# Five stages of a hybrid network on one core: depthwise sums, level sums, Mamba's residual, the router's search and the experts' normalisation

### Which function is being tuned?

```python
# L0: a quantized depthwise 3x3 convolution, RangeBN and relu, pointwise convolution, RangeBN and relu
h = conv_general_dilated(quant_measure(x), quantize_ste(dw_w), padding=1, groups=64) + qb
h = relu(range_bn(h, ...))          # needs the mean of the quantized levels of h over images and pixels
h = relu(range_bn(qconv2d(h, pw_w), ...))
x = h
# L1: group norm, selective scan with 128 channels and 16 states, residual
x = x + mamba(group_norm(x))
t = tokens(x)                       # 3136 tokens of 64 channels for each image
t = t + linear_attention(layer_norm(t))
# L2: a router picks the kk = 1567 tokens of largest weight in each image
weights = xn @ wr + br
sel = top_k(weights, kk)
t = t + scatter(gelu(xn[sel] @ w1 + b1) @ w2 + b2, times weights[sel])
t = t + window_attention(layer_norm(t))
# L3: 8 experts of hidden width 128 over every token, two of them weighted by a softmax gate
xn = (t - mean(t)) / sqrt(var(t) + 1e-5)
probs = softmax(xn @ gate_w + gate_b); cw = top2(probs)
t = t + sum(cw[e] * (gelu(xn @ W1[e] + b1[e]) @ W2[e] + b2[e]) for e in range(8))
```

### What was edited?

- Depthwise: the bias moves into `dw_edge`; ScalarE's scaling into `tt` and VectorE's add become one VectorE instruction that reads PSUM.
- Level sums (run twice): unrolled, three load buffers in place of two, levels written straight into `keep`, no drain for each pair.
- Mamba: `xres` has two halves of 64 partitions, used in turn by the images; the copy for image b+1 is issued in chunk 4 of image b, not after the store of image b.
- Router's search: four copies of the weights on 128 partitions test three thresholds at once, 16 passes of two bits in place of 32 of one; a matmul sums the flags of an image.
- Experts: the variance is summed by a matmul with a picking matrix into 2 x 14 rows of 224 in PSUM (28 of 64 rows used), where the logarithm and exponential are taken; the result is stored to DRAM and read back to 128 x 3136 (`rs_rows`). VectorE's copies of the mean are gone. Scaling comes four slots later, and so do gates and router chain.

```diff
 # depthwise
+                s.on(v.tensor_scalar(rows[:, :, :], rows[:, :, :], S.qw[:, 9:10], None, ALU.add))
...
-                        a.activation(tt[:, c % NB, :], pI[c % NB][:, 0:CH], ACT.Identity, bias=S.qw[:, 9:10],
-                                     scale=scale).then_inc(t_r, 1)
...
+                def add_taps(t, b, c):
+                    v.wait_ge(acc, NCH * t + c + 2)
+                    v.wait_ge(f_r, NCH * t + c + 2)
+                    v.scalar_tensor_tensor(ht[:, b, cols(c)], pI[c % NB][:, 0:CH], scale, ht[:, b, cols(c)], ALU.mult,
+                                           ALU.add).then_inc(sum_r, 1)
...
-                            v.tensor_tensor(ht[:, b, cols(c - 1)], ht[:, b, cols(c - 1)], tt[:, (c - 1) % NB, :], ALU.add)\
-                                .then_inc(sum_r, 1)
+                            add_taps(t, b, c - 1)
 # level sums
-                        v.tensor_scalar(junk[:, b, :], ku[:, b, :], 1.0, None, ALU.mult, ALU.add,
-                                        accum_out=S.ksum[:, bass.ds(t, 1)])
-                        if keep is not None:
-                            v.tensor_copy(keep[:, bass.ds(t, 1), :].rearrange("p a n -> p (a n)"), ku[:, b, :])
-                        v.drain().then_inc(junk_s, 1)
+                for t in range(S.NP):
+                    v.wait_ge(lev, t + 1)
+                    after(v, summed, t - 1)
+                    v.tensor_scalar(junk[:, t % 2, :], levels(t), 1.0, None, ALU.mult, ALU.add, accum_out=S.ksum[:, t:t + 1])\
+                        .then_inc(summed, 1)
 # Mamba
-                after(sp, stored, 16 * b)
-                sp.dma_start(xres[:, :], x0[0:C, :]).then_inc(xres_in, 16)
+                after(sp, stored, 16 * (b - 1))
+                after(sp, xres_in, 16 * b)
+                sp.dma_start(xres[side(b), :], x0[0:C, :]).then_inc(xres_in, 16)
...
-                if q == 1 and b > 0:
-                    keep(b)
+                if q == 4 and b + 1 < S.B:
+                    keep(b + 1)
 # router's search
+            for j in range(WAYS):
+                sp.dma_start(w[B * j:B * j + B, :], w_all).then_inc(loaded, 16)
...
+            for i, shift in enumerate(SHIFTS):
+                s.on(v.tensor_tensor(trial[:, :], code[:, :], ways[:, i:i + 1], ALU.bitwise_or))
+                s.done(v)
+                threshold()
+                v.tensor_scalar(junk[:, :], w[:, :], low, 0.0, ALU.is_ge, ALU.add, accum_out=cnt[:, 0:1])
+                s.on(v.drain())
+                s.done(v)
+                s.on(v.tensor_scalar(flag[:, :], cnt[:, 0:1], float(keep), None, ALU.is_ge))
+                assert s.n == flagged(i)
+                v.wait_ge(sum_ps, i + 1)
+                s.on(v.tensor_copy(step[:, :], ps[:, 0:1]))
+                s.done(v)
+                s.on(v.tensor_scalar(step[:, :], step[:, :], shift, None, ALU.logical_shift_left))
+                s.done(v)
+                s.on(v.tensor_tensor(code[:, :], code[:, :], step[:, :], ALU.bitwise_or))
+                s.done(v)
 # experts
-    NORM_AT, RSTD_AT, SCALE_AT, GATE_AT = 8, 23, 24, 28
+    NORM_AT, RSTD_AT, SCALE_AT, GATE_AT = 9, 24, 28, 32
...
+            def rstd_out(u):
+
+                sp.wait_ge(rs_r, 2 * u + 2)
+                for img in range(2):
+                    sp.dma_start(rs_rows[u % 2, img].rearrange("(r n) -> r n", n=HALF),
+                                 rsc[32 * img:32 * img + 2 * NCH, 1, :]).then_inc(rs_out, 16)
+                sp.wait_ge(rs_out, 32 * u + 32)
+                after(sp, xn_r, NCH * u)
+                for img in range(2):
+                    sp.dma_start(vs[rows(img), :], rs_rows[u % 2, img].partition_broadcast(C)).then_inc(rs_in, 16)
...
+                    if c == 2 and t < LAST:
+                        rstd_out(t + 1)
                     store(t, c)
...
-                after(pe, var_r, NCH * u + c)
+                after(pe, sq_r, NCH * u + c)
...
-                    for half in range(2):
-                        mm = pe.matmul(pN[rows(img), half, 256:256 + HALF], S.mean_m[rows(half), rows(half)],
-                                       sq[rows(half), c % 2, img, :], start=True, stop=True)
+                    mm = pe.matmul(pL[32 * img:32 * img + 32, 0:HALF], pick[:, c, :], sq[:, c % 2, img, :], start=(c == 0),
+                                   stop=(c == NCH - 1))
...
-                    a.activation(vs[:, :], vs[:, :], ACT.Ln, bias=S.eps).then_inc(rs_r, 1)
+                    a.activation(rsc[:, 0, :], pL[0:64, 0:HALF], ACT.Ln, bias=S.eps[0:64, :]).then_inc(rs_r, 1)
                     a.wait_ge(rs_r, 2 * u + 1)
-                    a.activation(vs[:, :], vs[:, :], ACT.Exp, scale=-0.5).then_inc(rs_r, 1)
+                    a.activation(rsc[:, 1, :], rsc[:, 0, :], ACT.Exp, scale=-0.5).then_inc(rs_r, 1)
...
-                    v.tensor_copy(out, pN[:, :, 256:256 + HALF]).then_inc(var_r, 1)
...
-                        v.wait_ge(rs_r, 2 * u + 2)
+                        v.wait_ge(rs_in, 32 * u + 32)
```

More of the change, by code:

```diff
@@ L627, in depthwise @@
 def depthwise(nc, S, x_pairs, h_pairs):
-    lev, xp_r, half_r, hs_r, acc, box, t_r, f_r, sum_r, red = (S.count(f"dw_{x}") for x in (
-        "levels", "padded", "two_cols", "three_cols", "taps", "box", "scaled", "rest", "sum", "reduced"))
+    lev, xp_r, half_r, hs_r, acc, box, f_r, sum_r, red = (S.count(f"dw_{x}") for x in (
+        "levels", "padded", "two_cols", "three_cols", "taps", "box", "rest", "sum", "reduced"))
     loaded, stored, border = S.counts("dw_loaded", 2), S.counts("dw_stored", 2), S.count("dw_border")
@@ L643, in sb @@
             return ctx.enter_context(nc.sbuf_tensor(f"dw_{name}", shape, dt))
-        xt, ku, ht, tt = sb("x", [P, 2, HW]), sb("k", [P, HW], U8), sb("h", [P, 2, HW]), sb("scaled", [P, NB, CH])
+        xt, ku, ht = sb("x", [P, 2, HW]), sb("k", [P, HW], U8), sb("h", [P, 2, HW])
         xp, hs = sb("xpad", [P, 2, PADW, PADW], F16), sb("rows", [P, 2, PADW, SIDE], F16)
@@ L698, in finish @@
                 def finish(t, half, b):
-                    for c in range(NCH):
-                        a.wait_ge(sum_r, two_back(t, c, NB) + 1)
-                        a.wait_ge(acc, NCH * t + c + 2)
-                        a.activation(tt[:, c % NB, :], pI[c % NB][:, 0:CH], ACT.Identity, bias=S.qw[:, 9:10],
-                                     scale=scale).then_inc(t_r, 1)
+                    pass
                 pairs(a, prepare, finish)
@@ L726, in finish @@
                         if c > 0:
-                            v.wait_ge(t_r, NCH * t + c + 1)
-                            v.wait_ge(f_r, NCH * t + c + 1)
-                            v.tensor_tensor(ht[:, b, cols(c - 1)], ht[:, b, cols(c - 1)], tt[:, (c - 1) % NB, :], ALU.add)\
-                                .then_inc(sum_r, 1)
[L731 to L734, removed]
+                            add_taps(t, b, c - 1)
+                    add_taps(t, b, NCH - 1)
                     v.wait_ge(sum_r, NCH * t + NCH + 1)
@@ L768, in _ @@
                         for c in range(NCH):
[L769 removed]
+                            pe.wait_ge(sum_r, two_back(t, c, NB) + 1)
                             for tap in range(9):
@@ L786, in level_sums, with levels, after @@
 def level_sums(nc, S, tag, src_pairs, qp, keep):
-    loaded, free, lev, junk_s = (S.counts(f"{tag}_loaded", 2), S.count(f"{tag}_free"), S.count(f"{tag}_levels"),
-                                 S.count(f"{tag}_summed"))
+    NB = 3
+    lev, summed = S.sem(f"{tag}_levels"), S.sem(f"{tag}_summed")
+    loaded = S.sems(f"{tag}_loaded", NB)
     with ExitStack() as ctx:
-        ht = ctx.enter_context(nc.sbuf_tensor(f"{tag}_h", [P, 2, HW], F32))
-        ku = ctx.enter_context(nc.sbuf_tensor(f"{tag}_k", [P, 2, HW], U8))
+        ht = ctx.enter_context(nc.sbuf_tensor(f"{tag}_h", [P, NB, HW], F32))
         junk = ctx.enter_context(nc.sbuf_tensor(f"{tag}_junk", [P, 2, HW], BF16))
-        start_counts(nc, S)
+        ku = ctx.enter_context(nc.sbuf_tensor(f"{tag}_k", [P, 2, HW], U8)) if keep is None else None
+        def levels(t):
+            return ku[:, t % 2, :] if keep is None else keep[:, t, :]
+        def after(eng, sem, n):
+            if n > 0:
+                eng.wait_ge(sem, n)
         with nc.Block() as block:
@@ L798, in _ @@
             def _(sp):
[L799 to L802, removed]
+                for t in range(S.NP):
+                    after(sp, lev, t - NB + 1)
+                    sp.dma_start(ht[:, t % NB, :], S.pair(src_pairs, t)).then_inc(loaded[t % NB], 16)
             @block.scalar
             def _(a):
-                a.sem_inc(free, 2)
@@ L807, in _ @@
[L807 to L815, removed]
+                for t in range(S.NP):
+                    if keep is None:
+                        after(a, summed, t - 1)
+                    a.wait_ge(loaded[t % NB], 16 * (t // NB + 1))
```

(128 more changed lines are left out.)

37 lines of the change are left out of this document (14 added, 23 removed).

### What does the profiler show before the change?

The page is one execution under the profiler, slowest core; times in us unless marked ns, Lnnn a source line. Parts: engine busy times, 40 slices in busy tenths (PEclk is TensorE's granted clock), DMA queues, the critical chain, the costliest instruction groups (busy, mean ns, idle before and its releaser), DMA issues. The chain is left out here.

```text
span 12110.6 us, 151066 instructions
## 1 busy us (share of the span) xinstructions
PE 9901.6 (82%) x43935; PEld 4099.9 (34%) x43935; DVE 8979.5 (74%) x12311; ACT 7320.5 (60%) x12613; POOL 7375.6 (61%) x6570
## 2 busy tenths in 40 slices
PE   2734888888888888888888889938988868888888
PEld 1311333333333333333333345522345532222222
DVE  7976999999999999999999965563244434444444
ACT  1365666676676766667666657724555545555555
POOL 2403888888888888888888865612222224444445
PEclk9867999999999999999999999979988879999999
DMA  3345555554555545554555432215411124545445
GB/s 137 118 167 190 171 168 171 176 175 168 173 173 176 171 168 175 176 168 168 173 173 176 167 104 93 94 38 192 160 50 47 44 61 113 121 116 126 117 115 118
DMA packets 301756, 1692.36 MB, mean 140 GB/s; under 512 B 43746, under 2 KB 108399, under 8 KB 251759
## 3 DMA queue, kind: packets, MB, share of 16 engines
q1 hardware_dynamic: 296580, 1681.87, 43.2%
q10 hardware_dynamic: 4394, 1.13, 0.0%
HBM read 1440.40 MB, written 216.76 MB: 137 GB/s over the span
## 5 line engine op out<-in xcount | busy, mean ns | idle before, releaser
L1446 POOL TENSOR_TENSOR mb_hC<-mb_state,mb_C 128x448 f32<-128x448 f32 x3584 | 4021.4, 1134 | 809.1 <-DVE mb_state L1267 786.3
L1374 PE MATMUL mb_pY<-mb_hC,ident 128*128 128x448 f32 x7168 | 3265.5, 541 | 0.5 <-POOL mb_hC L1446 0.4
L1267 DVE TENSOR_TENSOR_SCAN mb_state<-mb_dA,mb_state,mb_pB 128x448 f32<-128x448 f32 x2688 | 3034.3, 1134 | 1.0
L1150 ACT ACTIVATE mb_dA<-mb_delta,Aneg 128x448 f32<-128x448 f32 x3136 | 1970.5, 657 | 465.8 <-DVE mb_delta L1242 410.6
L1251 DVE TENSOR_TENSOR mb_pB<-mb_pB,mb_du 128x448 f32<-128x448 f32 x3136 | 1909.8, 609 | 9.3 <-PE mb_pB L1365 8.0
L2654 POOL TENSOR_TENSOR me_t<-me_t,me_y 128x448 f32<-128x448 f32 x896 | 1049.5, 1171 | 1225.9 <-DVE me_y L2643 1225.9
L1365 PE MATMUL mb_pB<-mb_bc,sel_bc 96*128 96x448 bf16 x3136 | 1112.5, 355 | 632.3 <-DVE mb_state L1267 628.3
L2544 ACT ACTIVATE me_hid<-me_pH,moe_b 128x448 f32<-128x448 f32 x1792 | 1032.7, 630 | 921.3 <-PE me_pH L2490 920.9
L1374 PEld LDWEIGHTS mb_pY<-mb_hC,ident 128*128 128x128 f32 x7168 | 1370.8, 191 | 382.1 <-issue 267.5
L2643 DVE SCALAR_TENSOR_TENSOR me_y<-me_pY,moe_b,me_cwide 128x448 f32<-128x448 f32 x896 | 611.7, 683 | 1141.4 <-PE me_pY L2499 1118.8
L1365 PEld LDWEIGHTS mb_pB<-mb_bc,sel_bc 96*128 96x128 bf16 x3136 | 300.9, 96 | 2278.0 <-issue 2138.3
(11 more groups left out here) (496 smaller groups left out, 16104.2 us busy)
## 6 DMA issues: line engine op xcount, KB each, us to landing
mb_C<-mamba_c SPq DMA_DIRECT2D x896, 896.0 KB, 4.4
me_cwide<-expert_weights SPq DMA_DIRECT2D x224, 896.0 KB, 10.1
mb_B<-mamba_c SPq DMA_DIRECT2D x224, 448.0 KB, 3.7
xe_x<-in_x_dram SPq DMA_DIRECT2D x16, 1568.0 KB, 6.5
dw_x<-in_x_dram SPq DMA_DIRECT2D x16, 1568.0 KB, 9.1
h_conv<-dw_h SPq DMA_DIRECT2D x16, 1568.0 KB, 6.1
hs_h<-h_conv SPq DMA_DIRECT2D x16, 1568.0 KB, 7.1
h_pointwise<-pw_h SPq DMA_DIRECT2D x16, 1568.0 KB, 5.1
```

Source lines behind the costliest of these rows:

```text
L1150: a.activation(dA[:, k % NDA, :], delta[:, g % 2, :], ACT.Exp, scale=S.Aneg[:, n:n + 1]).then_inc(exp_r, 1)
L1267: v.tensor_tensor_scan(h[:, n, :], *terms, h[:, n, CH - 1:CH] if g % NCH > 0 else 0.0, ALU.mult, ALU.add)\
L1374: pe.matmul(pY[:, 0:CH], S.ident[:, :], prod[:, J % NPR, :], start=False, stop=(n == N_ST - 1)).then_inc(y_r, 1)
L1446: g_eng.tensor_tensor(prod[:, J % NPR, :], h[:, n, :], cs[:, n, :], ALU.mult).then_inc(prod_r, 1)
```

### How long did it take before?

| what | value |
|---|---|
| median of 3 runs | 12111.29 us |
| the profiled execution's own time | 12112.33 us |
| its span | 12110.6 us |
| busy: PE, DVE, ACT, POOL | 9901.6, 8979.5, 7320.5, 7375.6 us |
| stretch 160 to 600 us (most of the depthwise stage): PE, DVE, ACT busy | 293.14, 414.51, 126.55 us, granted clock 0.86 |
| stretch 600 to 700 us (mostly the first level sums): DVE, ACT busy | 79.12, 44.41 us, 264 GB/s, DMA share 0.72 |
| second level sums: one read of the levels by ACT, one sum by DVE | 3000, 3420 ns; ACT waits for the loads 55.8 us in all |
| stretch 9940 to 12110 us (the experts): PE, DVE, ACT, POOL busy | 1868.73, 968.44, 1247.78, 1045.81 us, granted clock 0.96 |
| experts: logarithm and exponential of 128x3136 on ACT, 16 of each | 2908 and 2816 ns each |
| router's search: one counting pass of 32x3136 on DVE, 32 of them | 3467 ns each |
| 1568 KB loads from issue to landing, by stage; `me_cwide` 896 KB | 5.1 to 9.1 us; 10.1 us |
| `mb_yv` on DVE in Mamba: idle before it | 74.8 us in 30 times |

### What was expected?

The prediction took no single engine to bound the kernel, each touched stage having its own limit, and added five savings: 95 + 40 + 70 + 75 + 105 = 385 us, so about 11725 us, range 11640 to 11830 us.

### Faster or slower?

Run time went down by 3.4%.

The changed kernel takes 11700.65 us (median of 4 runs, 11696.47 to 11712.19) against 12110.57 us (median of 4 runs, 12100.06 to 12114.19): ratio 0.9664, 95% interval 0.9648 to 0.9681. That is 410 us less.

What follows compares the result with a forecast made beforehand.

Steps and rivals of the forecast that it cites:

- depthwise 95: Depthwise stage: VectorE's 96 adds lose 1.3 us each, 127 us, but only TensorE's wait counts, so 95 us saved.
- level sums 40: Level sums, both passes: the 28.6 us copy goes and a third buffer removes part of the load waits; 40 us saved.
- Mamba 70: Mamba stage: TensorE waits 82.8 us for the residual's copy in 31 image changes; copying chunks earlier saves 70 us.
- router's search 75: Router: the next stage waits 228.0 us for the mask, nearly all the search; 16 of 32 passes remain, saving 75 us.
- experts 105 us: Experts' stage, TensorE bound: shorter waits for hidden layer and mean, less the DRAM detour, net 105 us saved.
- The cause named: Experts: logarithm and exponential over 3136 columns take 5.7 us; at 224 columns nearly 5 us go, 15 times: 73 us.
- The 45.2 us of waits for the copied mean: Experts: TensorE's 45.2 us of waits for the mean that VectorE copied were to go entirely.
- a few us of matmuls: Experts: a few us of TensorE's matmul work were to go as well.
- the price of the way through DRAM: Experts: store and 1.6 MB read, 10 to 14 us against four 2.5 us slots; a few us per pair may return.
- A pass: Router's search: each of 32 passes was estimated at about 6 us, from 228.0 less some 35 us for other work.
- TensorE becomes the limit first: Depthwise: TensorE would limit before all 127 us of VectorE's adds were saved, so its wait, 95 us, was counted.
- The way in which it was to end slower: Experts: DRAM round trip stalls VectorE some 25 us in 16 pairs, costing 400 us; depthwise gains nothing; about 12150 us; slower 0.02.

### Why was the prediction right in its sum, and where its steps were off?

The forecast was 11725 us from five savings: depthwise 95, level sums 40, Mamba 70, router's search 75, experts 105 us. Measured were 11700.65 us and, from the stretches of the traces, 83, 55, 90, 73 and 111 us. The single errors are -12, +15, +20, -2 and +6 us, and part of the closeness of the sum is that they have both signs. The main cause of the 410 us is that in four stages a wait of the engine that set the pace was shortened or moved away (340 us from the stretches), and in the fifth, the router's search, half of a serial chain was cut (73 us). The stages are serial, so the savings add: the kernel with the experts' stage alone put back was 117 us slower than the changed one, that with Mamba's residual alone put back 82 us. The router's search was put back in no run; its share is read from the two traces.

- **Experts, 105 forecast, 111 found: the named cause held, and two terms of the rest were off in opposite directions.** The cause named was ScalarE's logarithm and exponential over 3136 columns, which held it 5.7 us in each pair and with it the gelus that TensorE waits for; 73 us had been forecast for it, and TensorE's wait for the hidden layer fell by 73.4 us. With these 5.7 us put back beside the small root the kernel was 77 us slower. The 45.2 us of waits for the copied mean went as forecast. For "a few us of matmuls" and for the price of the way through DRAM the forecast had left some -13 us together. In the traces TensorE's busy time fell by 19.9 us and its wait for the next pair's load by 18.3 us, which was not forecast, while its wait for VectorE's `me_y`, the weighted output of an expert, rose by 45.6 us, about as much as the copied mean had given.

  The round trip itself was sized well, at 10 to 14 us against four slots: from the end of the root to the first scaling 11.7 us pass, for four slots of some 2.3 us. Apart from the first pair VectorE waits 76.9 - 36.2 = 40.7 us for the root from DRAM, 2.7 us in each of 15 pairs. The prediction did not say that VectorE waited at the same place before, for the wide root: 77.9 us in 16 times, some 4.8 us in each pair. So that wait too became shorter. In the changed kernel's timeline:

```profile
10077.06 0.39 ACT L2583 ACTIVATE me_rstd_rows<-me_rstd_rows 64x224 f32<-64x224 f32 x1
...
10077.47 0.77 SPq L2442 DMA_DIRECT2D expert_rstd<-me_rstd_rows  x2
...
10079.28 1.09 SPq L2447 DMA_DIRECT2D me_rstd<-expert_rstd  x2
...
10089.15 1.16 DVE L2662 TENSOR_TENSOR me_x<-me_t,me_rstd 128x448 f32<-128x448 f32 x2 [2.01 <-DMA me_rstd<-expert_rstd]
```

  With the root one slot earlier 26 us of this wait went and the kernel gained 16 us; VectorE's wait for the wide gate weights rose by 10.5 us at the same time. (The loads of 1568 KB, given ahead of the prediction as landing in 5.1 to 9.1 us by stage, took up to 13.1 us in the kernel before, in this very stage.)

- **Router, 75 forecast, 73 found (79 in the search and selection, 6.6 lost ahead of it): right in size, from terms that were each a little off.** A pass was taken to be about 6 us; it is 5.39 us, from one trial to the next in the kernel before:

```profile
8030.62 0.15 DVE L1970 TENSOR_TENSOR rt_trial<-rt_code,rt_bit 32x1 int32<-32x1 int32 x1 [0.39 <-DVE rt_code L1983]
...
8031.34 3.47 DVE L1973 TENSOR_SCALAR_CACHE_REDUCE rt_eq<-rt_w,rt_fbits 32x3136 f32<-32x3136 f32 x1
...
8036.01 0.15 DVE L1970 TENSOR_TENSOR rt_trial<-rt_code,rt_bit 32x1 int32<-32x1 int32 x1 [0.39 <-DVE rt_code L1983]
```

  One of the changed kernel, from one count to the next, takes 5.78 us, with the matmul and its way back:

```profile
7787.71 3.48 DVE L2009 TENSOR_SCALAR_CACHE_REDUCE rt_junk<-rt_w,rt_fbits 128x3136 f32<-128x3136 f32 x1
...
7791.53 0.59 PE L1974 MATMUL rt_ps<-rt_flag,rt_same_image 128*128 128x1 f32 x2 [5.20 <-DVE rt_flag L2012]
7792.15 0.16 DVE L2015 CAST rt_way_step<-rt_ps 128x1 int32<-128x1 f32 x1 [0.68 <-PE rt_ps L1974]
...
7793.49 3.48 DVE L2009 TENSOR_SCALAR_CACHE_REDUCE rt_junk<-rt_w,rt_fbits 128x3136 f32<-128x3136 f32 x1
```

  32 x 5.39 less 16 x 5.78 is 80 us. Four times the partitions cost the count next to nothing (3467 and 3478 ns). The longer set-up, with four loads of the weights in place of one, took 14.7 us in place of 9.0 us, from the end of the stage ahead to the first count. TensorE's wait for the mask fell by 180 us, from 228.0 to 47.9, since TensorE takes part in the search now: 97.2 us of its idle time stand under another name. A wait's fall is not the saving; the stretch is.

- **Depthwise, 95 forecast, 83 found: the mechanism was misread and the size was somewhat too large.** The prediction said that VectorE's add between two SBUF tiles takes 1993 ns and that the new kind saves 1.3 us each time. No add takes that: the median is 608 ns and the longest 5467 ns, and 1993 ns is the mean of the two kinds. The 29 long ones of 96 had met GpSimd's adds, and what cost the time was that both operands lay in SBUF. With the scaled taps left in PSUM, so that the add had one SBUF operand only, all 96 took about 610 ns and the stage was as short as in the changed kernel, 326.9 us against 333.5 us, though scaling and add were two instructions again. The forecast came near all the same because it was read from TensorE's wait and not from the price of the add. That "TensorE becomes the limit first", so that its whole wait of 93.2 us goes, failed as the size: 37.0 us are still there as waits for VectorE's sums. On the other side TensorE's own busy time fell from 294.3 us (granted clock 0.85, stretch of 420 us) to 276.8 us (0.96, 337 us), which the forecast left out; how much of the 83 us this gave was not tried.

  By the Trainium skill, "SBUF — State Buffer", section "SBUF: two separate sides", VectorE with two SBUF inputs and GpSimd reading SBUF take turns at a shared pair of ports, and whoever comes second is blocked for the other's whole instruction. The trace agrees: the adds of 4.97 and 5.46 us end 0.48 us after GpSimd's adds of 5.41 and 5.90 us.

- **Level sums, 40 forecast, 55 found: the term was too small, and its larger part was put in the wrong place.** The prediction named the copy of 28.6 us and the third buffer; with 40 us in all that leaves some 11 us for the buffer, as it took a DMA share of 0.72 as near the limit. With three buffers the share was 0.87 at 367 GB/s, and 0.76 at 278 GB/s with two. One pass took 63.2 us with three buffers, 85 us with two and unrolled, and 91.5 and 88.2 us before. The third buffer gave 44 us of the two passes together; copy and drain gave 9. So VectorE, which had made the copy and was busy for 80.9 us of the 92 us around the first pass, set little of the pace: the loads set most of it.

- **Mamba, 70 forecast, 90 found in the traces and 82 by putting the old residual back: right cause, term too small.** The prediction counted less than the waits that it read (82.8 us of TensorE), without a reason. What it did not separate is which half of the edit works. With two halves but the copy issued in the old place, no longer waiting for the store, the kernel was as slow as with the old residual (91 us slower than the changed one). The wait for the store stood behind reads in the same issuing engine that took nearly as long. The earlier place is the cause; the second half is its condition. The 8 us between 82 and 90 are about the difference of one wait between the two kernels with the old residual, that of VectorE at the gate (`mb_yv`): 74.8 us before the change, 66.6 us with the residual put back. Why it differs is open.

The way in which it was to end slower, a round trip that stalls VectorE 25 us in each pair, did not come: 2.7 us is what it was.

### What carries over to other kernels?

Ask for the shortest, median and longest time of an instruction whose mean is odd: here the blocked instructions were counted as busy, and a mean of three times the median named a collision, not a cost; moving one operand to PSUM ended it. When a transfer is late, look at what its issuing engine does ahead of it before you take away the wait written beside it. Where a wait is shortened, expect the next transfer in line to take part of the gain, and cut the trace by stages to see what is left.

### What did the runs show of the hardware that was not expected?

- Loads of 1.6 MB ran at 367 to 370 GB/s with three load buffers and at 276 to 278 GB/s with two (256 to 266 GB/s in the kernel before, also with two). The Trainium skill, "SBUF — State Buffer", section "A bandwidth-pool intuition that's wrong (but worth ruling out)", gives about 358 GB/s between HBM and one core; the measured rate is a little above, and the measurement decides.
- On 128x448 f32 a fused multiply and add of VectorE from PSUM took 674 ns, a plain add from PSUM 610 ns, so the fused form costs 0.06 us more for each instruction.
- Over 128x3136 the logarithm and exponential took 2908 and 2816 ns on ScalarE, over 64x224 they took 442 and 390 ns: 14 times fewer columns, 7 times less time. From the end of the small root to the first scaling, over the store and the wide read, 11.7 us passed; VectorE stood idle for 2.7 us of them in each of 15 pairs.
